# Rows of y as two float32r parts: one-pass segment products, a ring of four units

### What is the reference?

```python
def gnn(x, W1, b1, W2, b2, edge_index):          # x: layernorm of the input
    dst, nbr = edge_index[0], edge_index[1]
    agg = segment_sum(x[nbr], dst, num_segments=n)
    cnt = segment_sum(ones, dst, num_segments=n)
    mean = agg / maximum(cnt, 1.0)[:, None]
    return x @ W1.T + b1 + mean @ W2.T + b2

x = x + gnn(layernorm(x), ...)
x = x + ffn(layernorm(x), ...)                   # gate, top 2 of 8 experts, hidden width 1024
```

### What was edited?

Each row of y is stored as two float32r parts side by side, 2 KB a row: the rounded copy and what the rounding leaves. ScalarE writes y into a float32 buffer of three tiles, and GpSimd makes both parts of each tile from it. The gathers fetch both parts, and each half of a unit is multiplied in two float32r products (the rounded copy with two columns of ones, then the remainder, into the same sums). The ring has four units and is freed one unit behind.

```diff
-RU = 8
-BACK = 4
+RU = 4
+BACK = 1
...
-    ytab = nc.dram_tensor("ytab", [NP, D], F32, kind="Internal").ap()
+    ytab = nc.dram_tensor("ytab", [NP, 2 * D], F32, kind="Internal").ap()
...
+            def keep_high(t):
+
+                pool.wait_ge(s_y, t + 1)
+                if t >= YB and t % 4 == 0:
+                    pool.wait_ge(s_yst[t // 4 % 3], 16 * (t // YB))
+                pool.tensor_copy(ybuf[t // 4 % 3][:, t % 4, 1], y32[:, t % 3]).then_inc(s_yhigh, 1)
+
+            def keep_low(t):
+
+                pool.wait_ge(s_yhigh, t + 1)
+                pool.tensor_tensor(ybuf[t // 4 % 3][:, t % 4, 0], y32[:, t % 3], ybuf[t // 4 % 3][:, t % 4, 1].bitcast(F32),
+                                   ALU.subtract).then_inc(s_ylow, 1)
...
-                        pool.indirect_dma_start(out=rows[:, v % RU, h, 0:D], out_offset=None, in_=ytab[:, :],
+                        pool.indirect_dma_start(out=rows[:, v % RU, h, 0:2 * D].bitcast(F32), out_offset=None, in_=ytab[:, :],
...
-                act.activation(ybuf[:, t % YB, :], bank[t % 4][:, 0:D], ACT.Copy, scale=rstd[:, t:t + 1]).then_inc(s_y, 1)
+                act.activation(y32[:, t % 3], bank[t % 4][:, 0:D], ACT.Copy, scale=rstd[:, t:t + 1]).then_inc(s_y, 1)
...
                     for h in range(HALVES):
-                        mm = pe.matmul(bank[bank_of(n)][:, 0:W], onehot[n // QUAD % 2][:, n % QUAD, h, :], pair[:, h * W:(h + 1) * W],
-                                       start=(h == 0), stop=(h == HALVES - 1))
+                        lanes, a = onehot[:, n // QUAD % 2, n % QUAD, h, :], h * WP
+                        pe.matmul(bank[bank_of(n)][:, 0:WP - D], lanes, pair[:, a + D:a + WP], start=(h == 0), stop=False)
+                        mm = pe.matmul(bank[bank_of(n)][:, 0:D], lanes, pair[:, a:a + D], start=False, stop=(h == HALVES - 1))
```

More of the change, by code:

```diff
@@ L10 @@
 F16 = mybir.dt.float16
+F32R = mybir.dt.float32r
 I32 = mybir.dt.int32
@@ L28 @@
 W = D + 1
+WP = 2 * D + 2
 EPS = 1e-5
@@ L232, in gnn_moe @@
         xn = sb("xn", [P, U, D])
+        y32 = xn[:, U - 3:U]
+        assert CHMAX * PC // 2 <= (U - 3) * D
         total, less_mean, square = (sb(n, [P, NT]) for n in ("total", "less_mean", "square"))
@@ L241, in gnn_moe @@
         gate_b = sb("gate_b", [P, E])
-        ROOM = 23100
+        rows_flat = sb("rows", [P, RU * HALVES * WP], F32R)
+        rows = rows_flat[:, :].rearrange("p (r h w) -> p r h w", h=HALVES, w=WP)
+        onehot_flat = sb("onehot", [P, 2 * QUAD * HALVES * P], F32R)
+        onehot = onehot_flat[:, :].rearrange("p (b k h m) -> p b k h m", b=2, h=HALVES, m=P)
+        ybuf = [a[:, 0:4 * 2 * D].rearrange("p (u s d) -> p u s d", s=2, d=D)
+                for a in (rows_flat[:, 0:4 * 2 * D], rows_flat[:, 4 * 2 * D:8 * 2 * D], onehot_flat)]
+        ROOM = 16940
         arena = sb("arena", [P, ROOM])
@@ L255, in take16 @@
             return take(-(-n // 2), F16)[:, 0:n]
-        rows_flat = take(RU * HALVES * W)
-        rows = rows_flat.rearrange("p (r h w) -> p r h w", h=HALVES, w=W)
         free_from = room[0]
@@ L285, in gnn_moe @@
         onehot16 = [take16(QUAD * HALVES * P).rearrange("p (k m) -> p k m", m=P) for _ in range(2)]
-        onehot = [take(QUAD * HALVES * P).rearrange("p (k h m) -> p k h m", h=HALVES, m=P) for _ in range(2)]
-        junk = [onehot[k // 8][:, k % 8 // 2, k % 2].bitcast(F16) for k in range(2 * U)]
         rowidx = [take(CHMAX, I32) for _ in range(2)]
         lane2 = [take16(SMAX * HALVES * 2).rearrange("p (k h r) -> p k h r", h=HALVES, r=2) for _ in range(2)]
+        used_to = room[0]
         offs, slot = ([take(SMAX, I32) for _ in range(2)] for _ in range(2))
@@ L303, in gnn_moe @@
         edge_b = take(2)
[L305 to L309, removed]
+        room[0] = free_to
+        junk = [take16(D) for _ in range(2 * U)]
+        assert room[0] <= used_to
+        room[0] = free_to
         hT = take(HB * T).rearrange("p (k n) -> p k n", k=HB)
@@ L312, in gnn_moe @@
         ysb = take(2 * TT * D).rearrange("p (b n d) -> p b n d", b=2, n=TT)
-        assert room[0] <= free_from
+        assert room[0] <= used_to
         room[0] = free_from
@@ L375, in gnn_moe @@
         s_w2s, s_w2c = sem("w2_summed"), sem("w2_centred")
-        s_mm, s_y = (sem(n) for n in ("linear_done", "y_copied"))
+        s_mm, s_y, s_yhigh, s_ylow = (sem(n) for n in ("linear_done", "y_copied", "y_high_kept", "y_low_kept"))
         s_xt = [sem(f"xt_in{i}") for i in range(NB)]
@@ L453, in store_y @@
                 n = min(4, NT - 4 * j)
-                sp.wait_ge(s_y, 4 * j + n)
+                sp.wait_ge(s_ylow, 4 * j + n)
                 b = j % 3
-                sp.dma_start(y_v[:, 4 * j:4 * j + n, :], ybuf[:, 4 * b:4 * b + n, :]).then_inc(s_yst[b], 16)
+                sp.dma_start(y_v[:, 4 * j:4 * j + n, :],
+                             ybuf[b][:, 0:n].rearrange("p u s d -> p u (s d)").bitcast(F32)).then_inc(s_yst[b], 16)
             for i in range(NB):
@@ L600, in cleared @@
                 pool.memset(agg3[:, at, D:W], TINY).then_inc(s_clear, 1)
-            for i in range(BY_DVE):
-                means(i)
-            for i in range(NB):
-                cleared(i)
+            def keep_high(t):
[7 more added lines that the diff above has]
+                                   ALU.subtract).then_inc(s_ylow, 1)
+            for i in range(BY_DVE - 1):
+                means(i)
+            for t in range(NT + 1):
+                if t == BY_DVE:
+                    means(BY_DVE - 1)
+                if t < NT:
+                    keep_high(t)
+                if t > 0:
+                    keep_low(t - 1)
+                if t % U == 4 and t > U:
+                    cleared(t // U - 1)
+            cleared(NB - 1)
             for b in range(3):
                 pool.wait_ge(s_yst[b], 16 * (5 if b == 0 else 4))
-            pool.memset(rows[:, :, :, D:W], 1.0).then_inc(s_ones, 1)
+            pool.memset(rows[:, :, :, 2 * D:WP].bitcast(F32), 1.0).then_inc(s_ones, 1)
             for g in G:
@@ L717, in keep_y @@
                 act.wait_ge(s_mm, t + 1)
-                if t >= YB:
-                    act.wait_ge(s_yst[t // 4 % 3], 16 * (t // YB))
+                if t >= 3:
+                    act.wait_ge(s_ylow, t - 2)
                 if t % U == 0:
                     act.wait_ge(s_rstd, t // U + 1)
-                act.activation(ybuf[:, t % YB, :], bank[t % 4][:, 0:D], ACT.Copy, scale=rstd[:, t:t + 1]).then_inc(s_y, 1)
+                act.activation(y32[:, t % 3], bank[t % 4][:, 0:D], ACT.Copy, scale=rstd[:, t:t + 1]).then_inc(s_y, 1)
             def spread(t):
@@ L758, in lanes_widened @@
                     act.wait_ge(s_agg, QUAD * (q - 1))
-                act.activation(onehot[q % 2].rearrange("p k h m -> p (k h) m"), onehot16[q % 2], ACT.Copy).then_inc(s_oh, 1)
+                act.activation(onehot[:, q % 2].rearrange("p k h m -> p (k h) m"), onehot16[q % 2], ACT.Copy).then_inc(s_oh, 1)
             def turned_in(p):
@@ L870, in pstaging @@
                 act.activation(pstage[:, b], pidx[:, bass.ds(j * TT, TT)], ACT.Copy).then_inc(s_pst, 1)
+            act.wait_ge(s_yst[2], 16 * 4)
             lanes_widened(0)
@@ L1070, in _ @@
             pe.wait_ge(s_ones, 1)
-            pe.wait_ge(s_y, NT)
+            pe.wait_ge(s_ylow, NT)
             def self_part(t):
@@ L1197, in _ @@
                         m = min(16, SEGS[g] - k)
-                        at = loaded(ENG.PE, slot[g % 2], k, m, (RU - 1) * HALVES * W)
+                        at = loaded(ENG.PE, slot[g % 2], k, m, (RU - 1) * HALVES * WP)
                         upto = [n_units & COUNTS for n_units in loaded(ENG.PE, need[g % 2], k // 2, m // 2, UNIT0[NG])]
@@ L1205, in _ @@
                         pe.wait_ge(s_sum, free_after(n))
-                    pair = rows_flat[:, bass.ds(at[k % 16], HALVES * W)]
+                    pair = rows_flat[:, bass.ds(at[k % 16], HALVES * WP)]
                     for h in range(HALVES):
-                        mm = pe.matmul(bank[bank_of(n)][:, 0:W], onehot[n // QUAD % 2][:, n % QUAD, h, :], pair[:, h * W:(h + 1) * W],
-                                       start=(h == 0), stop=(h == HALVES - 1))
+                        lanes, a = onehot[:, n // QUAD % 2, n % QUAD, h, :], h * WP
+                        pe.matmul(bank[bank_of(n)][:, 0:WP - D], lanes, pair[:, a + D:a + WP], start=(h == 0), stop=False)
+                        mm = pe.matmul(bank[bank_of(n)][:, 0:D], lanes, pair[:, a:a + D], start=False, stop=(h == HALVES - 1))
                     mm.then_inc(s_agg, 1)
@@ L1438, in segment_units @@
                 step(v.tensor_scalar(slot_t[0:1, 0:n], unit_i[0:1, 0:n], RU - 1, None, ALU.bitwise_and))
-                begun(v.tensor_scalar(slot[b][0:1, 0:n], slot_t[0:1, 0:n], HALVES * W, None, ALU.mult))
+                begun(v.tensor_scalar(slot[b][0:1, 0:n], slot_t[0:1, 0:n], HALVES * WP, None, ALU.mult))
             def segment_bounds(s):
```

### What does the profiler show before the change?

One profiled execution on the slowest core, in us unless ns is written; L12 is line 12 of the kernel. 1 busy time (PEld: TensorE's weight loads), 2 busy tenths in 40 slices (PEclk: granted clock), 3 DMA queues, 4 the chain that ended last, 5 costly groups with the idle time before them and its releaser, 6 DMA issues. The chain is left out here.

```text
span 2000.5 us, 39654 instructions
## 1 busy us (share of the span) xinstructions
PE 1755.4 (88%) x10576; PEld 1487.7 (74%) x10576; DVE 1010.4 (51%) x2239; ACT 867.2 (43%) x2514; POOL 1224.8 (61%) x1141
## 2 busy tenths in 40 slices
PE   6887998798877887867777889999999999999997
PEld 4655875587555666655655668999999999999997
DVE  6868978898567777544444576411111111111111
ACT  5922841277211555411111586644444444444443
POOL 1167777778777777777777743444444444445443
PEclk9989999899999899899898898999999999999999
DMA  9233333333333333344443667734334243342421
GB/s 315 89 91 100 93 99 98 99 87 86 103 98 102 92 90 91 97 118 128 135 136 111 181 199 261 231 86 124 60 100 124 43 118 75 82 122 38 122 37 20
DMA packets 113103, 224.21 MB, mean 112 GB/s; under 512 B 27286, under 2 KB 76604, under 8 KB 107094
## 3 DMA queue, kind: packets, MB, share of 16 engines
q0 software_dynamic: 61152, 129.45, 26.3%
q1 hardware_dynamic: 31568, 74.06, 10.9%
q10 hardware_dynamic: 20262, 19.24, 3.0%
HBM read 371.77 MB, written 34.91 MB: 203 GB/s over the span
## 5 line engine op out<-in xcount | busy, mean ns | idle before, releaser
L619 POOL DMA_INDIRECT arena<-ytab,arena x784 | 832.3, 1062 | 244.3 <-issue 229.1
L1208 PE MATMUL bank<-arena 128*128 x2356 | 653.3, 415 | 169.3 <-SPq L498 156.0
L1208 PEld LDWEIGHTS bank<-arena 128*128 128x128 f32 x2356 | 448.9, 204 | 280.7 <-issue 224.7
L893 ACT ACTIVATE arena<-bank,agg 128x128 f32<-128x128 f32 x840 | 308.6, 368 | 404.9 <-PE bank L1243 347.9
L759 ACT ACTIVATE arena<-arena 128x1024 f32<-128x1024 f16 x148 | 156.3, 1056 | 598.9 <-DVE arena L1568 581.3
L1243 PEld LDWEIGHTS bank<-arena,agg 128*128 128x128 f32 x3360 | 392.2, 192 | 5.5 <-issue 0.3
L1243 PE MATMUL bank<-arena,agg 128*128 128x128 f32 x3360 | 393.9, 276 | 0.2 <-issue 0.2
L1858 DVE TENSOR_TENSOR agg<-agg,bank 128x257 f32 x589 | 247.7, 421 | 285.4 <-PE bank L1208 251.5
L1259 PE MATMUL bank<-agg,arena 128*128 128x256 f32 x1680 | 380.2, 379 | 0.3 <-DMA agg<-in_b 0.2
L652 POOL DMA_INDIRECT out<-arena x105 | 171.1, 1630 | 325.6 <-issue 239.4
L1259 PEld LDWEIGHTS bank<-agg,arena 128*128 128x128 f32 x1680 | 311.0, 190 | 38.7 <-DMA agg<-in_b 0.8
(11 more groups left out here) (265 smaller groups left out, 1439.9 us busy)
## 6 DMA issues: line engine op xcount, KB each, us to landing
agg<-in_w SPq DMA_DIRECT2D x210, 1024.0 KB
agg<-in_b SPq DMA_DIRECT2D x105, 128.0 KB
arena<-ytab,arena POOLq DMA_INDIRECT x784
ytab<-arena SPq DMA_DIRECT2D x12, 512.0 KB, 3.2
arena<-in_xt ACTq DMA_DIRECT2D x24, 256.0 KB, 3.0
node<-in_x SPq DMA_DIRECT2D x6, 896.0 KB, 12.3
agg<-in_xt SPq DMA_DIRECT2D x6, 896.0 KB, 12.9
out<-node ACTq DMA_DIRECT2D x6, 896.0 KB
```

Of the source, the lines that this page charges most:

```text
L619: pool.indirect_dma_start(out=rows[:, v % RU, h, 0:D], out_offset=None, in_=ytab[:, :], in_offset=bass.IndirectOffsetOnAxis(ap=rowidx[g % ...
L893: act.activation(hT[:, m, :], hidden_bank(j, m)[:, 0:T], ACT.Relu, bias=b1b[:, b, m:m + 1]).then_inc(s_fr, 1)
L1208: mm = pe.matmul(bank[bank_of(n)][:, 0:W], onehot[n // QUAD % 2][:, n % QUAD, h, :], pair[:, h * W:(h + 1) * W], start=(h == 0), stop=(h = ...
```

### How fast was the old version?

| | us |
|---|---|
| median of the runs | 1999.29 |
| profiled execution | 2002.29 |
| its span | 2000.5 |
| TensorE busy | 1755.4 (88%) |
| VectorE busy | 1010.4 (51%) |
| ScalarE busy | 867.2 (43%) |
| GpSimd busy | 1224.8 (61%) |

### Did it help?

Run time went up by 2.7%.

The changed kernel took 2055.13 us (median of 8 runs) beside 2000.82 us for the kernel before: a ratio of 1.0274, 95% interval 1.0253 to 1.0295, or some 54 us slower.

A forecast was written before the change was run, and what follows sets the result against it. The prediction took GpSimd's issuing of 784 gathers as the bound. It summed 1,999 + 8 (start) + 8 (stalls) - 10 (drain) = about 2,005 us, range 1,985 to 2,042 us.

The forecast's parts named there:

- what bounds the kernel: Gathers from 108.2 to about 1,184 us: GpSimd's issue of 784 takes about 1,070 us, independent of the row's length.
- the start: Before the first gather: two GpSimd operations a tile at 1.2 to 1.6 us and doubled stores; gathers start some 8 us later.
- the waits for free places: GpSimd's gathers into the ring: last ones stretch by some 8 us as data doubles; with four units a few waits return.
- the drain: After the last gather, segments running to about 1,207 us: shorter products and a shorter ring save about 10 us.
- the experts' part: The expert stage behind the drain: said to be untouched.
- The way to the other side: Last 50 segments: TensorE's relief, about 0.8 us each, all reaches the end, start hardly later: 1,975 us; over 0.5% faster 0.20.

### Why was the prediction right on the bound and wrong on the time?

**The main cause.** The change is 54 us slower because what it added lies on the path that GpSimd's gathers set, and what it saved does not. Three additions weigh about as much each. The short ring, put alone into the kernel before, stretched the gathers from 1074.9 to 1108.3 us and cost 18 to 19 us at the end (2024.39 beside 2006.51 us, ratio 1.0096). GpSimd's making of the two parts held the first gather back: without it the gathers of the changed kernel began at 113.2 us in place of 134.5 us and its span fell by 20.3 us. The second KB of every gathered row: with gathers of 1 KB the changed kernel's stretch fell by 13.4 us and its span by 17.8 us (ratio 1.0161 in place of 1.0274). By the spans these are 57 us of a whole of 54; the first was added to the kernel before and the others were taken out of the changed one, so they need not add up. A later start of 5.0 us stayed without GpSimd's parts; there ScalarE waited 3.9 us in one piece for a store of the doubled rows. Whether eight places would have hidden the second KB was not run.

**Right: what bounds the kernel.** The prediction said that the issue of 784 gathers on GpSimd sets the pace, that its cost does not depend on the row's length, and that TensorE's relief lies beside it. One gather took 1.062 us at 1 KB and 1.054 us at 2 KB. With the products alone changed, the kernel took 1998.57 us beside 2000.83 us, and the gathers' stretch was 1071.4 us beside 1074.9 us.

**Wrong: the start, said to be 8 us later, was 26.3 us later.** The prediction gave GpSimd's two operations 1.2 to 1.6 us a tile, beside copies of y in 64 us, 1.3 us a tile. The second figure is a misreading: the 64 us that the trace shows are 39 copies and not all 49, so a tile took 1.64 us. The first came out: the two operations took a mean of 1.57 us a tile. The failed step is the overlap: the prediction knew VectorE to be busy there, but it let the engines run side by side, each at its mean pace, and put at nothing that one stands still behind another. Undisturbed the two operations cost 0.39 and 0.72 us, which would have kept up. But beside VectorE's half-precision operations they are held up, hold VectorE up, and through a buffer of only three tiles hold ScalarE and so TensorE up: TensorE's products for y waited 9.5 us for ScalarE's copies, 3.6 us before. The timeline of the changed kernel shows one cast that waited out a whole row of VectorE operations (start, us, what; the lines left out are other operations of that row and of other engines):

```profile
87.77 8.53 POOL L615 CAST onehot<-xn 128x256 fp32r<-128x256 f32 x1 [1.04 <-ACT xn L751]
88.04 0.67 DVE L1429 TENSOR_TENSOR xn<-iota_c,arena 125x1008 f16<-125x1008 f16 x1
...
95.37 0.67 DVE L1437 TENSOR_TENSOR arena<-arena 125x1024 f16<-125x1024 f16 x1
95.97 0.25 DVE L1476 SCALAR_TENSOR_TENSOR arena<-arena,bank 128x112 f32<-128x112 f32 x1
96.15 0.25 DVE L1477 SCALAR_TENSOR_TENSOR arena<-arena,bank 128x112 f32<-128x112 f32 x1
96.27 0.72 POOL L620 TENSOR_TENSOR onehot<-xn,onehot 128x256 fp32r<-128x256 f32 x1
96.55 0.98 DVE L1428 TENSOR_TENSOR arena<-iota_c,arena 125x1024 f16<-125x1024 f16 x1
97.08 0.47 ACT L751 ACTIVATE xn<-bank,rstd 128x256 f32<-128x256 f32 x1 [4.26 <-POOL onehot L620]
```

The cast ends only when VectorE turns to float32 operations with an input in PSUM, and ScalarE has waited 4.26 us for it and the subtraction behind it. The copies of y, 8.6 us behind those of the kernel before at the 33rd tile (77.9 us), were 17.7 us behind at the 37th (97.1 us) and 22.2 us at the last. Such a wait came once in a trace; the other operations of the two kinds took at most 2.3 us. The Trainium skill, "SBUF — State Buffer", section "SBUF: two separate sides", says that VectorE and GpSimd share a pair of ports as an exclusive lock, held for a whole instruction, while the other blocks. The trace agrees as to the blocking; but here the cast stayed out for 8.53 us and some fifteen instructions, far longer than one, and the measurement decides.

**Wrong: the waits for free places, said to be 8 us with the last gathers, came with a stretch that grew by 39.5 us.** The prediction took 13.5 us of such waits as a sign of a ring with room to spare, and did not ask what the eight places had been hiding. With four, GpSimd may start a unit only when the unit three back has landed and the one four back is used up: one unit is 2.5 us of issue (two gathers of 0.95 us and 0.30 us each), so from the start of a unit's second gather some 6.2 us pass before GpSimd would wait for its landing, and some 8.7 us before it would wait for its use. A landing where the chain of waits goes through one took a median of 3.0 us with 1 KB rows and the old products, and 3.7 us with 2 KB; SyncE's load of sixteen counts adds 3.3 us every sixteenth unit, and a block of other products on TensorE 3.4 us. Around 940 us a landing of 3.63 us, a load of 3.29 us and half a microsecond of handing on made 7.4 us, and GpSimd stood still for 1.2 us; around 1,005 us a landing of 4.50 us, a block of 3.41 us and the products of three segments passed the 8.7 us by 2.2 us. Splitting the loads into fours took 7.6 us off the span, halving the bytes 13.4 us off the stretch; neither removed the waits (64.0 and 62.0 us of 76.0 us were left), and the old ring of eight with 1 KB rows had next to none (10.4 us with the products alone). The prediction's own place for the stalls, the last gathers with the transfers near their limit, is there too: the transfers' share was 0.97 from 1,184 to 1,210 us, and the longest wait, 6.15 us, came at 1,223.7 us behind a load that took SyncE 6.00 us. But some 28 of the 49 us that the waits took beyond the issue came before 1,105 us.

**Right in size, half right in cause: the drain.** The prediction gave 10 us back behind the last gather, from shorter products and a shorter ring. It was 11.5 us; but the ring alone, with the old products, gave 14.5 us, and the products alone gave none (817.6 us beside 817.3 us). The last segment product ended 26.5 us after the last gather before the change, 12.6 us with the ring alone, 24.0 us with the products alone and 10.0 us in the changed kernel. It is no free gain: fewer units are left over because the gathers themselves ended later. And the experts' part, which the prediction called untouched, took 795.8 us from the last segment product to the end, beside 790.8 us; with the float32r products it was 2 to 5 us longer in every kernel, for a reason that no run looked into.

**The way to the other side, 1,975 us by TensorE's relief over the last 50 segments, did not come.** (Its sum, 40 us off, still holds the 8 us of a later start that its condition had taken away; without them it is 1,967 us.) With the products alone the kernel gained 2.3 us and not 40: the gathers set the pace as before, and in the last stretch TensorE used the shorter products up in a lower clock. In the changed kernel four products of a segment took 0.74 us from the first's start to the last's end at 505.2 us, at the upper clock of 2.4 GHz, and 1.22 us at 1,213.6 us, at 1.2 GHz, beside 1.04 us for the four passes before at the upper clock. From 1,140 to 1,184 us the clock was 0.89 before, and 0.50 with the products alone: TensorE was busy 42.7 of 44 us, no less than before.

### What carries over to other kernels?

A ring's length is not judged by how little is waited on it at its present length; add up what can come late at once (a landing, the helper engine's own loads, the longest block of other work on the consumer) and hold it against the issue time of the places that remain. Work moved to GpSimd beside a VectorE that runs half-precision operations back to back is not priced by its own duration, nor is VectorE's. And before the consumer's operations are made shorter, look at whether it waits for its input: here TensorE waited 156 us for rows already, and the products alone were worth 2.3 us.

### What did the runs show of the hardware that was not expected?

- One 0.39 us cast on GpSimd took 8.53 us behind VectorE operations on half-precision data in SBUF; the same cast took 8.53 us again in the trace with SyncE's loads by four, and in the trace with 1 KB gathers it happened to a subtraction, for 9.23 us.
- Shorter products lowered the granted clock of the whole kernel: a mean of 0.881 with the products alone and 0.864 in the changed kernel, beside 0.955 before and 0.956 with the ring alone.
- A load of sixteen counts from SBUF into SyncE's registers took 3.27 to 3.29 us where it stood on the changed kernel's chain before 1,100 us, 0.205 us a register, and the signal that freed a place came only behind it. Near the end of the gathers a load of thirteen took 6.00 us.
- A gather's cost on GpSimd did not depend on the row: a median of 0.946 us at 2 KB and 0.947 us at 1 KB.
